# Three of eight rows of six input tiles summed by accumulating DMAs instead of VectorE, and small constants moved to another DMA queue

### What is the reference?

```python
y = lax.conv_general_dilated(x, conv_w, (1, 1), [(1, 1), (1, 1)], ..., feature_group_count=C) + conv_b   # x: 128 x 64 x 64 x 128
y = lax.reduce_window(y, 0.0, lax.add, (1, 8, 8, 1), (1, 8, 8, 1), 'VALID') / 64
h = concatenate([cls_tok, y.reshape(b, -1, C)], axis=1)            # 65 tokens of 128
h = h + attn(layernorm(h))     # 3 stages: y = irfft(rfft(y) * rfft(f_i)) * x[..., i + 1]
h = h + ffn(layernorm(h))      # gate, top 2 of 8 experts: gelu(xn @ W1 + b1) @ W2 + b2, two layer norms
```

### What does the change do?

Tiles 1 to 6 now load five rows (1, 2, 3, 0, 7) in the ordinary way. Rows 4, 5 and 6 are added to the buffers of rows 1, 2 and 3 by three DMAs that GpSimd issues with an adding operation, each as soon as its destination row has landed. VectorE then makes two row additions for such a tile instead of five. Such a tile takes 5 ring places, so that four fit into the ring. Tiles 0 and 7 stay as they were. The stage orders of all engines are computed anew from the changed graph. Of the 13 constants the eight small ones go out from ScalarE's queue, ahead of its half of tile 0; SyncE keeps the five large ones. The semaphore still counts all 13.

```diff
@@ -54,14 +54,14 @@
 KEPT_ROWS = (0, 1, 7)
 ROW_PLACE = {r: n for n, r in enumerate(KEPT_ROWS + (2, 3, 4, 5, 6))}
 LOAD_ORDER = (1, 3, 2, 4, 5, 6, 0, 7)
-LOAD_SOME = (1, 2, 0, 7)
-
-
-SUMMED = ((1, 3), (2, 4), (1, 5), (2, 6))
-SUM_TILES = ()
-
-ROW_PLAN = ((1, 3), (2, 4), (1, 5), (2, 6), (1, 2))
-ROW_AFTER = {2: (0,), 3: (1,), 4: (2, 3)}
+LOAD_SOME = (1, 2, 3, 0, 7)
+
+
+SUMMED = ((1, 4), (2, 5), (3, 6))
+SUM_TILES = (1, 2, 3, 4, 5, 6)
+
+PLAN_ALL = (((1, 3), ()), ((2, 4), ()), ((1, 5), (0,)), ((2, 6), (1,)), ((1, 2), (2, 3)))
+PLAN_SUMMED = (((1, 3), ()), ((1, 2), (0,)))
 COL_ADDS = 4
 WHOLE_ADDS = 4
 TERM_OPS = 2
@@ -86,19 +86,19 @@
     return LOAD_SOME if t in SUM_TILES else LOAD_ORDER
 
 
-def row_adds(t):
-
-    return range(len(SUMMED) if t in SUM_TILES else 0, len(ROW_PLAN))
+def row_plan(t):
+
+    return PLAN_SUMMED if t in SUM_TILES else PLAN_ALL
 
 
 def added(t, n):
 
-    return sum(len(row_adds(u)) for u in range(t)) + row_adds(t).index(n) + 1
+    return sum(len(row_plan(u)) for u in range(t)) + n + 1
 
 
 def place(t, r):
 
-    return (sum(len(loaded(u)) for u in range(t)) + ROW_PLACE[r]) % RING
+    return (sum(RING // 4 if u in SUM_TILES else RING // 2 for u in range(t)) + ROW_PLACE[r]) % RING
 
 
 def place_users(n):
@@ -122,13 +122,12 @@
 def sums_landed(t, n):
 
     dst = SUMMED[n][0]
-    users = [u for u in SUM_TILES if u < t and any(place(u, r) == place(t, dst) for r, _ in SUMMED)]
-    return 2 * len(users) + n // 2 + 1
+    return 1 + sum(u < t and place(u, r) == place(t, dst) for u in SUM_TILES for r, _ in SUMMED)
 
 
 def freed_by(t, r):
 
-    return max(n for n, (_, src) in enumerate(ROW_PLAN) if src == r)
+    return added(t, max(n for n, ((_, src), _) in enumerate(row_plan(t)) if src == r))
 
 
 def columns(g):
@@ -150,6 +149,8 @@
 
 HOP = 280
 
+LAG = 3000
+
 
 def stage_graph():
 
@@ -176,12 +177,11 @@
             after, prev = [], last_user(t, r)
             if prev:
                 u, q = prev
-                after = [("terms", u, TERM_OPS - 1)] if q in KEPT_ROWS else [("rows", u, freed_by(u, q))]
+                after = [("terms", u, TERM_OPS - 1) if q in KEPT_ROWS else ("rows", u, freed_by(u, q) - added(u, -1) - 1)]
             put("DMA", 1750 if t else 1600, 0, "load_x", t, r, after)
         for n, (dst, src) in enumerate(SUMMED if t in SUM_TILES else ()):
-            put(f"LAG{t}_{n}", 3000 if n < 2 else 9000, 0, f"landed{t}_{n}", t, n,
-                [("load_x", t, dst) if n < 2 else ("issue_sum", t, n - 2)])
-            put(f"SUM{t}_{n}", 9000, 0, f"load_sum{t}_{n}", t, n, [("issue_sum", t, n)])
+            put(f"LAG{t}_{n}", LAG, 0, f"landed{t}_{n}", t, n, [("load_x", t, dst)])
+            put(f"SUM{t}_{n}", 8000, 0, f"load_sum{t}_{n}", t, n, [("issue_sum", t, n)])
         if t == 0:
             put("DMA", 3800, 0, "load_mixer")
         if t == 2:
@@ -215,14 +215,13 @@
         for t in range(GROUP_START[g], last_t + 1):
             for n in range(len(SUMMED)) if t in SUM_TILES else ():
                 put("POOL", 950, w - 9, "issue_sum", t, n, [(f"landed{t}_{n}", t, n)])
-            for n in row_adds(t):
-                dst, src = ROW_PLAN[n]
-                after = [("load_x", t, dst), ("load_x", t, src)] + [("rows", t, b) for b in ROW_AFTER.get(n, ())] \
-                    if t not in SUM_TILES else [(f"load_sum{t}_{b}", t, b) for b in range(len(SUMMED))]
-                put("DVE", 1225, w, "rows", t, n, after)
+            for n, ((dst, src), earlier) in enumerate(row_plan(t)):
+                after = [(f"load_sum{t}_{b}", t, b) for b, (r, _) in enumerate(SUMMED) if r in (dst, src)] \
+                    if t in SUM_TILES else [("load_x", t, dst), ("load_x", t, src)]
+                put("DVE", 1225, w, "rows", t, n, after + [("rows", t, b) for b in earlier])
             for n in range(COL_ADDS):
                 put("DVE", (1350, 960, 560, 560)[n], w, "cols", t, n,
-                    [("cols", t, n - 1)] if n else [("rows", t, len(ROW_PLAN) - 1), ("load_x", t, 0), ("load_x", t, 7)])
+                    [("cols", t, n - 1)] if n else [("rows", t, len(row_plan(t)) - 1), ("load_x", t, 0), ("load_x", t, 7)])
             for n in range(WHOLE_ADDS):
                 put("DVE", (420, 290)[n % 2], w, "whole", t, n, [("cols", t, COL_ADDS - 1)])
             for n in range(TERM_OPS):
@@ -524,7 +523,7 @@
             wc_summed wc_ready cls_col_ready spectra_summed spectra_ready taps_ready
             cls_steps cls_part_hi_ready cls_part_ready cls_hid_ready cls_ffn2_done cls_out_steps""".split()}
         x_row = [sem(f"x_row{n}") for n in range(RING)]
-        x_sum = {}
+        x_sum = {n: sem(f"x_sum{n}") for n in sorted({place(t, r) for t in SUM_TILES for r, _ in SUMMED})}
         w1_loaded = [sem(f"w1_loaded{e}") for e in range(NE)]
         w2_loaded = [sem(f"w2_loaded{e}") for e in range(NE)]
         XROW = 16
@@ -540,16 +539,16 @@
         CLS_NORMED = 1 + NORM
         CLS_OUT = CLS_NORMED + 4
 
-        consts = [(cls_h[:, 0, :], cls_row[0, 0, :].partition_broadcast(P)), (cls_col[:, :], cls_col_d),
-                  (centre, centre_d), (wp, w_proj), (wf, w_filt),
-                  (pe_mats, pe_mats_d.rearrange("p (a b) -> p a b", a=4)),
-                  (ident[:, :], ident_d), (cw[:, :, :], conv_w), (cb[:, :], conv_b),
-                  (wg[:, :], w_gate), (iota[:, :], iota_d), (ln_gc[:, :], ln_g), (ln_bc[:, :], ln_b)]
+        consts = [(centre, centre_d), (wp, w_proj), (wf, w_filt),
+                  (pe_mats, pe_mats_d.rearrange("p (a b) -> p a b", a=4)), (ident[:, :], ident_d)]
+        small = [(cls_h[:, 0, :], cls_row[0, 0, :].partition_broadcast(P)), (cls_col[:, :], cls_col_d),
+                 (cw[:, :, :], conv_w), (cb[:, :], conv_b), (wg[:, :], w_gate), (iota[:, :], iota_d),
+                 (ln_gc[:, :], ln_g), (ln_bc[:, :], ln_b)]
         mixer_w = [(dft[:, :, :], dft_d.rearrange("p (a b) -> p a b", a=2)),
                    (idft[:, :, :], idft_d.rearrange("p (a b) -> p a b", a=2)), (spread[:, :], spread_d),
                    (b2s[:, :, :], b2_blocks), (b1s[:, :, :], b1)]
         out_w = [(out_gr[:, :], out_g.partition_broadcast(P)), (out_br[:, :], out_b.partition_broadcast(P))]
-        CONSTS, MIXER_W, OUT_W = 16 * len(consts), 16 * len(mixer_w), 16 * len(out_w)
+        CONSTS, MIXER_W, OUT_W = 16 * len(consts + small), 16 * len(mixer_w), 16 * len(out_w)
         windows = x.rearrange("b (i r) (j m) c -> (b i) r j (m c)", r=POOL, m=POOL)
 
         def load_half(eng, t, r, half, p0, blocks):
@@ -571,7 +570,7 @@
                     if prev and prev[1] in KEPT_ROWS:
                         eng.wait_ge(S["terms_ready"], TERM_OPS * (prev[0] + 1))
                     elif prev:
-                        eng.wait_ge(S["rows_added"], added(prev[0], freed_by(*prev)))
+                        eng.wait_ge(S["rows_added"], freed_by(*prev))
                     if plain(g):
                         load_half(eng, t, r, 0, 0, BLOCKS // 2)
                         if t:
@@ -669,10 +668,7 @@
                     dst, src = SUMMED[k]
                     first = GROUP_START[GROUP_OF[g]] * IMG * NWIN
                     half = g - GROUP_START[GROUP_OF[g]]
-                    if k < 2:
-                        eng.wait_ge(x_row[place(g, dst)], XROW * landings(g, dst))
-                    else:
-                        eng.wait_ge(x_sum[place(g, dst)], XROW * sums_landed(g, k - 2))
+                    eng.wait_ge(x_row[place(g, dst)], XROW * landings(g, dst))
                     eng.dma_start(xb[:, place(g, dst), :],
                                   windows[first:first + BLOCKS, src, half * HALF:(half + 1) * HALF],
                                   accum_op=ALU.add).then_inc(x_sum[place(g, dst)], XROW)
@@ -930,6 +926,8 @@
                 last.then_inc(S["gelu_done"], 1)
 
 
+            for dst, src in small:
+                eng.dma_start(dst, src).then_inc(S["consts_loaded"], 16)
             for r in LOAD_ORDER:
                 load_half(eng, 0, r, 1, P // 2, BLOCKS // 2)
             eng.wait_ge(S["fills"], 2)
@@ -1143,24 +1141,25 @@
 
             def add_rows(t, n):
 
-                dst, src = ROW_PLAN[n]
-                for before in ROW_AFTER.get(n, ()):
-                    if before in row_adds(t):
-                        eng.wait_ge(S["rows_added"], added(t, before))
+                (dst, src), earlier = row_plan(t)[n]
+                for before in earlier:
+                    eng.wait_ge(S["rows_added"], added(t, before))
                 if t in SUM_TILES:
-                    for last in (2, 3):
-                        eng.wait_ge(x_sum[place(t, SUMMED[last][0])], XROW * sums_landed(t, last))
-                elif n not in ROW_AFTER:
-                    landed(t, dst)
-                if src > 2 and t not in SUM_TILES:
-                    landed(t, src)
+                    for b, (r, _) in enumerate(SUMMED):
+                        if r == src or r == dst and not earlier:
```

(8 more changed lines are left out.)

### What did one profiled run look like?

How to read it: one execution, slowest core, us unless ns; L and a number is a source line. 1 busy time by engine, 2 the same in 40 slices (tenths; PEclk the granted TensorE clock), 3 DMA queues, 4 the chain that set the end, 5 groups by cost and what they waited for, 6 DMA issues and landing times.

```text
span 273.4 us, 4786 instructions; the slowest of 8 cores (269.1 to 273.4 us)
## 1 busy us (share of the span) xinstructions
PE 223.1 (82%) x1695; PEld 204.0 (75%) x1695; DVE 176.6 (65%) x482; ACT 110.1 (40%) x307; POOL 91.9 (34%) x122
## 2 busy tenths in 40 slices
PE   0006989999797899299999974999999899999960
PEld 0003788999796787188989974888999789999950
DVE  0006996799995888889998789999783404413000
ACT  0002501103486420125654437445352745587750
POOL 0000392002789643510322177033115302134533
PEclk9999996899999999869999999999998589999996
DMA  3999999999599960049399019900000010000000
GB/s 88 238 219 210 377 319 341 325 333 233 170 323 323 340 245 12 0 138 337 143 282 329 7 47 249 246 19 0 1 2 0 0 23 0 2 0 2 2 17 11
DMA packets 15783, 40.70 MB, mean 149 GB/s; under 512 B 3056, under 2 KB 5136, under 8 KB 15760
## 3 DMA queue, kind: packets, MB, share of 16 engines
q1 hardware_dynamic: 13904, 37.77, 45.7%
q10 hardware_dynamic: 1856, 2.63, 4.1%
HBM read 39.86 MB, written 0.53 MB: 148 GB/s over the span
## 4 chain that ended last, share of the span: by engine, by line
PE 53%; DVE 17%; POOL 9%; issue 6%; SPq 5%; ACT 4%; DMA 4%; ACTq 0%; POOLq 0%; DVEq 0%
PE bank L703 51%; DVE xb L1158 6%; DMA xb<-in_x 4%; SPq L583 3%; POOL acc L689 3%; DVE xb L1176 3%; ACT hid L905 3%; POOL w_lo L666 2%; POOL rstd L609 2%; DVE xb L1187 1%; SPq L558 1%; POOL cls_hid L662 1%; DVE prod L1267 1%; DVE terms L1204 1%; ACT scaled L905 1%
## 5 line engine op out<-in xcount | busy, mean ns | idle before, releaser
L905 ACT ACTIVATE hid<-bank,b1s 128x256 f32<-128x256 f32 (+2 forms) x160 | 57.1, 434 | 48.0 <-PE bank L703 45.9
L703 PE MATMUL bank<-w2s,hid 128*128 128x128 f32 x512 | 65.7, 276 | 1.0 <-ACT scaled L905 0.8
L703 PEld LDWEIGHTS bank<-w2s,hid 128*128 128x128 f32 x512 | 61.3, 192 | 2.1 <-issue 1.2
L689 POOL TENSOR_TENSOR acc<-acc,scaled 128x256 f32<-128x256 f32 (+1 forms) x40 | 29.9, 747 | 84.0 <-ACT scaled L905 83.0
L1158 DVE TENSOR_TENSOR xb<-xb 128x1024 f32<-128x1024 f32 x40 | 50.0, 1279 | 0.1
L703 PE MATMUL bank<-xn_hi,w_hi 128*128 128x256 f32 x96 | 31.6, 329 | 1.4 <-DVE xn_lo L1293 0.8
L703 PE MATMUL bank<-spread_sb,terms 128*128 128x128 f32 (+5 forms) x180 | 27.9, 316 | 4.3 <-DVE terms L1204 4.2
L703 PEld LDWEIGHTS bank<-spread_sb,terms 128*128 128x128 f32 (+1 forms) x180 | 25.9, 218 | 6.0 <-DVE terms L1204 5.3
L1176 DVE TENSOR_TENSOR xb<-xb 128x384 f32<-128x384 f32 (+2 forms) x32 | 29.8, 930 | 0.7
L703 PE MATMUL bank<-xn_lo,w_hi 128*128 128x256 f32 x96 | 27.9, 291 | 0.0
L703 PE MATMUL bank<-xn_hi,w_lo 128*128 128x256 f32 x96 | 27.8, 290 | 0.0
(11 more groups left out here) (129 smaller groups left out, 326.1 us busy)
## 6 DMA issues: line engine op xcount, KB each, us to landing
xb<-in_x SPq DMA_DIRECT2D x48, 512.0 KB, 11.7
xb<-in_x SPq DMA_DIRECT2D x24, 256.0 KB, 9.6
xb<-in_x ACTq DMA_DIRECT2D x8, 256.0 KB, 11.5
w_stage<-in_w SPq DMA_DIRECT2D x8, 256.0 KB, 12.6
w2s<-in_w SPq DMA_DIRECT2D x8, 256.0 KB, 12.5
spread_sb<-in_spread SPq DMA_DIRECT2D x1, 736.0 KB, 11.6
out_dram<-ot ACTq DMA_DIRECT2D x6, 64.0 KB, 3.1
hid<-in_w_proj SPq DMA_DIRECT2D x1, 256.0 KB, 9.2
```

Of the source, the lines that this page charges most:

```text
L689: eng.tensor_tensor(acc[:, g % 2, 0:nt], acc[:, g % 2, 0:nt], scaled[:, k % 2, 0:nt, :], ALU.add)\
L703: return nc.tensor.matmul(o, lhsT, rhs, start=start, stop=stop)
L905: return nc.scalar.activation(o, i, f, **kw)
```

### How long did it take before?

| | |
|---|---|
| time, median of 3 runs | 275.71 us (274.63 to 289.69) |
| profiled execution | 275.43 us, span of its slowest core 273.4 us |
| spans of the 8 cores | 269.1 to 273.4 us |
| busy, share of span | PE 82%, PE weight load 75%, VectorE (DVE) 65%, ScalarE (ACT) 40%, GpSimd (POOL) 34% |
| chain that ended last, by engine | PE 53%, DVE 17%, POOL 9%, issue 6%, SyncE's queue 5%, ACT 4%, DMA 4% |
| DMA | 40.70 MB, mean 149 GB/s |

### Faster or slower?

The kernel now needs 4.6% more time.

The change made the kernel slower: ratio 1.046 to the kernel before, 95% interval 1.037 to 1.055. For the changed kernel these are the executions at 287.7 and 288.0 us; the median over all four is 291.3 us (287.7 to 296.0). The profiled execution took 287.7 us, the span of its slowest core (core 2) is 285.9 us, against 273.4 us (core 7) before. The medians of the cores of die 0 are 284.5 and 270.7 us.

A forecast was written before the change was run, and what follows sets the result against it. Bounds: up to about 40 us a chain from the last constant through VectorE, then mainly TensorE, with holes where VectorE is fuller. Sum: 275.7 - 4 (start) - 6 (row additions) + 1 (GpSimd) = 266.7; predicted 266.5 us, range 258 to 277.

The forecast's parts named there:

- GpSimd gets 18 issues, I estimate 1 us lost: GpSimd's added issues, six for tiles 1 and 2 near a stretch where it is busy 22.1 of 29 us: 1 us lost.
- The way to the other side: Tiles 1 and 2: adding transfers land late under saturated DMA, holding the first group some 12 us; near 282 us, chance 0.14.
- First compute about 5 us earlier, worth 4 us: Kernel start: constants land sooner, tile 0's rows 2 to 3 us earlier, its last column work perhaps 4 us sooner.
- Of 15.1 us of idle TensorE I count 6 us recovered: Stretches 65-94, 110-126, 156-171 us: removing 18 row additions, 23.0 us of VectorE, recovers 6 us of idle TensorE.
- The tail: End of the kernel, without any row addition: claimed to keep its length, so no gain or loss.

### Why was the prediction wrong?

The prediction was 266.5 us, range 258 to 277, faster with a chance of 0.66. Measured were 287.8 us, ratio 1.046 (1.037 to 1.055).

**The main cause.** Moving rows 4 to 6 of six tiles from VectorE's additions to adding DMAs costs about 12 us net by two things, of which the first makes the second larger. First, an adding transfer occupies the DMA engines 5.18 us per MB where the same transfer as a copy takes 3.14 and plain loads 3.2 to 3.4; 9.44 MB of them take 48.9 instead of 29.6 us of engines that were busy at a share of 0.97 up to 134.8 us, so rows landed late. With the addition left out (the rows overwrite their destination, and rows are missing from the sums) and all else the same, the ratio fell from 1.046 to 1.011 (1.004 to 1.018), and GpSimd's wait for rows from 24.8 to 13.0 us in the mean of the cores. Second, GpSimd issues a sum only when its destination row has landed, in a fixed order. On the profiled core it stood 31.9 us on such waits, and the scale of the layer norm of group 1 (tiles 1 and 2) ran 10.3 us after its statistics, behind sums for tile 6, which only a later group needs, instead of at once; TensorE was idle for 10.0 us there, against 5.2 us in the kernel before. With the same sums placed behind that operation the ratio was 1.025 (1.013 to 1.036). With both interventions together one comparable execution took 275.0 us against 273.7 to 275.4 of before: nothing of the loss was left that this shows.

**Where the loss lies.** The transposes of group 1's normalised tokens come 18.6 us later than before (134.8 against 116.2 us), and what is behind them takes 6.1 us less. Ahead of them TensorE has the same 604 or 605 matmuls. It is idle 8.2 us longer although it started 8.2 us earlier (41.5 against 33.3 us), and it is busy 10.4 us longer (93.3 against 82.9 us), at a mean granted clock of 0.86 instead of 0.96. So the loss is not idle time alone: a good part of it is the same matmuls at the lower clock. That the new waits are what lowered the clock fits the run with the constants alone, but no run here held the clock while it kept the waits.

**"GpSimd gets 18 issues, I estimate 1 us lost."** This is the step that failed: the only loss in the sum was 1 us for GpSimd's own time, and the forecast put the adding transfers' price on the DMA engines and the waits for destination rows at nothing. In their place 18.6 us were lost up to group 1's transposes. The issues alone occupy GpSimd for 17.6 us, and ahead of them it waits 31.9 us. What counts is not how busy GpSimd is (34% before) but what stands behind a waiting instruction in its order: at 122 us the small power on which TensorE depended. The forecast also placed the issues of tiles 1 and 2 near 65 to 94 us; they ran at 38 to 41 and 47 to 50 us.

**The way to the other side.** The prediction named a rival: adding transfers of tiles 1 and 2 land late under saturated DMA, and a fixed order holds other work, some 12 us, ending near 282 us. That mechanism was right. The 282 is not worked out: 12 us on top of its sum of 266.7 gives 278.7, and 287.8 were measured. It was placed in the first group only. There the normalised tokens came 4.2 us later (70.6 against 66.4 us), although tile 0's terms had been 4.2 us earlier, so some 8 us were lost; the larger part came between there and group 1's transposes. The rival was also given a chance of only 0.14. The DMA share of the kernel before was 1.01 from 26 to 65 us and 0.86 from 65 to 94, and no row gave the price of an adding transfer; with that the chance was too low.

**"First compute about 5 us earlier, worth 4 us."** TensorE and VectorE did start 8 us earlier in the profile of the change, and tile 0's column work 4.2 us earlier. It was worth nothing: with only the constants moved the ratio was 1.000 (0.9945 to 1.0057). In that run VectorE started 5.2 us earlier, then waited 3.6 us for rows of tile 0, and its column work began only 1.3 us earlier. TensorE finished its idle matmuls early, waited 3.35 us for tile 0's terms, and the convolution behind it took 8.28 instead of 5.78 us at a granted clock of 0.50. The convolution ended 1.3 us later than before. The idle matmuls were placed for a later start; moved ahead with it, they no longer reach up to the convolution.

**"Of 15.1 us of idle TensorE I count 6 us recovered."** VectorE lost 21.1 us of row additions as said. A gain of this size is there, behind group 1's transposes: on the profiled cores the rest of the changed kernel took 151.1 instead of 157.2 us for the same 1091 matmuls, with TensorE idle for 12.2 instead of 17.0 us, and on all eight cores 150.7 to 151.9 against 156.5 to 157.3. Whether the fewer additions bring it, or other work that VectorE had done in the meantime (84.2 us left against 96.9), no run parts. With copies and the later order together that rest took 154.0 to 155.3 us on four cores, so the later order gives part of it back, and the whole kernel gained nothing (275.0 us). The reason given was too simple in one place: VectorE was less busy than TensorE from 65 to 94 us (24.78 against 24.91), and of the 5.9 us of idle TensorE from 110 to 126 us, 5.21 are one wait for group 1's `xhat`, the normalised tokens, during which VectorE ran no row addition.

**The tail** did not keep its length. Behind the last row addition the changed kernel had 94.6 us left and the kernel before 86.9 (from 191.3 and 186.5 us), since TensorE still had 669 matmuls to do there instead of 605: VectorE had run ahead of it.

**What stays open.** The fixed orders come from a graph in which a sum takes 8 us on a resource of its own and no time of the DMA engines. That this is why the sums of tile 6 were placed so early is argued from the code. Orders from a graph that counts them were not run. With sums only for tiles 3 to 6, and orders computed for that, GpSimd did not wait for a row on seven of eight cores, and the ratio was 1.008 (0.9996 to 1.0165): not a proven loss, and no gain. How much of the copies' gain comes from GpSimd's shorter issues (578 against 958 ns, about 7 us over 18) is open too. That nothing but the two causes is left rests on one execution, in which TensorE still waited 12.0 us for VectorE's terms, against 4.2 before.

### What carries over to other kernels?

Work that moves from a compute engine to the DMA engines is free only if the DMA engines are free then; read their share in the stretch, and price an adding transfer from a trace (here 1.65 times a copy). In a fixed order every issue that waits for data is a barrier for all that stands behind it, so place it behind the operations on which the critical engine depends, and as late as its consumer allows. When the start of a kernel moves, look at what keeps TensorE busy up to its first real work: matmuls placed to hold the clock can end too early, and the start gained is lost at half clock. And compare two kernels at a point of the work that both have, and not in the same microseconds.

### What did the hardware show that was not expected?

- An adding DMA from HBM into SBUF, 512 KB each, took 5.18 us of all 16 engines per MB, the same transfers as copies 3.14 us: 1.65 times. In the trace the adding is paid by the DMA engines; as copies, the transfers on GpSimd's queue are no dearer than those on SyncE's (3.25 to 3.4 us per MB).
- The issue of an adding DMA occupied GpSimd 958 ns (median) in the changed kernel, that of a copy of the same shape in the same order 578 ns. It is no fixed price: with sums for tiles 3 to 6 only, the adding issues took 590 to 1607 ns, median 1128.
- 36 matmuls of the convolution took 5.78 us where TensorE had waited 0.90 us ahead of them and 8.28 us where it had waited 3.35 us, with a granted clock of 0.80 and 0.50 in the 5 us from 40 us on.
- In the changed kernel, with more waits of TensorE, the same 604 or 605 matmuls up to group 1's transposes kept it busy for 93.3 instead of 82.9 us, at a mean granted clock of 0.86 instead of 0.96.
